# A third couple of small tables read by one-hot products in a recommendation tower

**Profile.** How to read it: one execution, slowest core, us unless ns; L and a number is a source line. 1 busy time by engine, 2 the same in 40 slices (tenths; PEclk the granted TensorE clock), 3 DMA queues, 4 the chain that set the end, 5 groups by cost and what they waited for, 6 DMA issues and landing times.

```text
span 362.1 us, 5079 instructions
## 1 busy us (share of the span) xinstructions
PE 324.5 (90%) x1504; PEld 107.8 (30%) x1504; DVE 291.5 (80%) x284; ACT 148.9 (41%) x1063; POOL 180.6 (50%) x223
## 2 busy tenths in 40 slices
PE   0979969879989899889998979989899999889997
PEld 0323322323323233223333222223233333223232
DVE  1667627897999999999947999999999799996530
ACT  1011000553819547275527645654475417500032
POOL 5787777777777778877673303473203021300000
PEclk9999969998999999999999999999999999999999
DMA  7441514193132122222122011040100100000000
GB/s 219 113 138 24 187 39 141 31 318 116 25 87 84 40 71 77 81 79 72 26 59 66 22 58 60 2 142 5 59 0 2 59 0 2 1 0 2 0 0 0
DMA packets 12356, 22.70 MB, mean 63 GB/s; under 512 B 4405, under 2 KB 4917, under 8 KB 12330
## 3 DMA queue, kind: packets, MB, share of 16 engines
q1 hardware_dynamic: 7722, 17.66, 14.3%
q0 software_dynamic: 4608, 4.73, 6.0%
HBM read 22.38 MB, written 0.00 MB: 62 GB/s over the span
## 4 chain that ended last, share of the span: by engine, by line
PE 69%; POOL 16%; issue 6%; DVE 6%; DMA 2%; ACT 0%; DVEq 0%
PE u_ps L660 26%; PE u_ps L675 18%; POOL kept L400 16%; PE z_ps L692 13%; PE t_ps L698 6%; DVE unit_prod L538 4%; PE u_ps L732 2%; PE t_ps L609 2%; DMA kept<-in_tbl,ids_sb 2%; DVE prod L525 1%; PE u_ps L698 1%; DVE unit_sums L545 1%; DMA ids_sb<-in_ids 1%; PE t_ps L739 1%; PE t_ps L631 0%
## 5 line engine op out<-in xcount | busy, mean ns | idle before, releaser
L525 DVE TENSOR_TENSOR prod<-u_ps,x 128x1024 f32<-128x1024 f32 x120 | 144.0, 1215 | 32.0 <-PE u_ps L660 18.8
L466 ACT ACTIVATE unit_prod<-unit_prod 128x64 f32<-128x64 f32 x512 | 122.9, 242 | 92.9 <-DVE unit_prod L538 92.8
L660 PE MATMUL u_ps<-x,w_pair 64*128 64x512 f32 x480 | 129.1, 633 | 9.3 <-DVE unit_prod L538 7.1
L538 DVE TENSOR_TENSOR unit_prod<-u_ps,kept 128x1024 f32<-128x1024 f32 x80 | 96.6, 1213 | 5.5 <-PE u_ps L675 5.3
L466 ACT ACTIVATION_READ_ACCUMULATOR unit_prod<-unit_prod 128x1 f32 x512 | 96.0, 188 | 0.0
L675 PE MATMUL u_ps<-w_unit,x 64*128 64x512 f32 x320 | 88.4, 629 | 4.6 <-DVE prod L525 3.4
L400 POOL DMA_INDIRECT gathered<-in_tbl,ids_sb x80 | 75.6, 945 | 23.6 <-issue 22.5
L413 POOL TENSOR_TENSOR unit_prod<-unit_prod 128x512 f32<-128x512 f32 (+4 forms) x60 | 36.4, 606 | 87.4 <-DVE unit_prod L538 83.6
L400 POOL DMA_INDIRECT kept<-in_tbl,ids_sb x64 | 65.3, 1020 | 20.8 <-issue 19.2
L660 PEld LDWEIGHTS u_ps<-x,w_pair 64*128 64x128 f32 x480 | 41.3, 190 | 86.8 <-DVE unit_prod L538 34.6
L692 PE MATMUL z_ps<-prod,selector 128*32 128x512 f32 x480 | 57.7, 598 | 0.0
(11 more groups left out here) (30 smaller groups left out, 54.3 us busy)
## 6 DMA issues: line engine op xcount, KB each, us to landing
w_pair<-in_w_pairs SPq DMA_DIRECT2D x15, 512.0 KB, 3.7
w_unit<-in_w_units SPq DMA_DIRECT2D x10, 512.0 KB, 3.2
w_sb<-in_w SPq DMA_DIRECT2D x1, 1792.0 KB, 8.2
gathered<-in_tbl,ids_sb POOLq DMA_INDIRECT x80, 2.4
h_part<-in_ids_t SPq DMA_DIRECT2D x4, 256.0 KB
kept<-in_tbl,ids_sb POOLq DMA_INDIRECT x64, 2.4
z_sb<-in_tbl SPq DMA_DIRECT2D x4, 224.0 KB
w_sb<-in_w SPq DMA_DIRECT2D x1, 512.0 KB, 8.6
```

The source lines that it names most:

```text
L466: last = nc.scalar.activation(product, product, ACT.Copy, accum_out=sums_of(k)[:, side, f:f + 1])
L525: nc.vector.tensor_tensor(prod[:, n % PROD_RING, :, :], u_ps[:, u:u + SIDES, :], by, ALU.mult).then_inc(prod_ready, 1)
L538: nc.vector.tensor_tensor(unit_prod[:, k % UNIT_PROD_RING, :, :], u_ps[:, at:at + SIDES, :], by, ALU.mult).then_inc(prod_ready, 1)
L660: last = nc.tensor.matmul(u_ps[:, SIDES * (s % U_RING) + side, :], w_pair[half, c % W_RING, at * P:(at + 1) * P], x[half, movers[side], :] ...
```

**Old kernel.**

| What | Before |
|---|---|
| Median of 3 runs | 362.86 us |
| Profiled execution, its own time | 363.93 us |
| Its span | 362.1 us |
| PE busy | 324.5 us (90%) |
| DVE (VectorE) busy | 291.5 us (80%) |
| ACT (ScalarE) busy | 148.9 us (41%) |
| POOL (GpSimd) busy | 180.6 us (50%) |
| Mean granted TensorE clock | 0.986 |

**Computes.**

```python
# ids (512, 40), 40 tables of 64 columns: 21 have 1000 rows, the others 1250 to 125000
e = stack([tbl_f[ids[:, f]] for f in range(40)], axis=1)          # 512 x 40 x 64
# for each of the 780 pairs i < j of fields: W is 780 x 64 x 64
z[b, p] = sum_e (e[b, i_p, :] @ W[p])[e] * e[b, j_p, e]            # 512 x 780
h = concatenate([z, dense_ctx], axis=1)                            # 512 x 796
h = maximum(h @ W_top1 + b_top1, 0)                                # 512 x 512
h = maximum(h @ W_top2 + b_top2, 0)                                # 512 x 256
y = h @ W_top3                                                     # 512 x 1
```

**Modification.**

`HOT_COUPLES` gets a third couple, number 4. The six fields of the three couples are tables of 1000 rows. 17 couples are gathered in place of 18. The octets become the couples (1, 3, 5, 6) and (7, 8, 9, 10), where they were (1, 3, 4, 5) and (6, 7, 8, 9). By the functions of the slot lists there are now 128 pair slots and 72 unit slots, 200 in all as before, and the first unit slot is number 24, where it was number 18. The hot couple 4 is filled ahead of slot 8, where the gathered couple 4 was. The broadcast ids of the hot couples need six tiles of 512 and lie in the space of the layer 1 weights (seven tiles), where they lay in `h1_part` (four tiles).

```diff
-HOT_COUPLES = (0, 2)
+HOT_COUPLES = (0, 2, 4)
...
-        hot_ids = h1_part[:, 0:2 * len(HOT_COUPLES), :].rearrange("p (c a) b -> p c a b", a=2).bitcast(I32)
+        hot_ids = w1_sb[:, 0:2 * len(HOT_COUPLES), :].rearrange("p (c a) b -> p c a b", a=2).bitcast(I32)
...
             load_hot(0)
             load_pair_chunk(0)
             load_hot(1)
+            load_hot(2)
```

**Effect.** Faster: a run takes 0.7% less time than it did.

The changed kernel takes 360.53 us in the median of 7 runs (359.93 to 360.76) against 362.77 us (362.55 to 364.72) of the kernel before: a ratio of 0.993, with an interval of 0.9912 to 0.9948; the medians are 2.24 us apart. The time was forecast at 361.3 us, and a gain of over 0.5% with a chance of 0.43. The profiled execution of before (363.93 us) was one of its longer ones, that of after (360.53 us) is a median one, so the two traces differ by 3.6 us of span (362.1 and 358.5 us), some 1.4 us more than the medians.

A forecast was written before the change was run, and what follows sets the result against it. Gather waits were to bound TensorE in the first 83 us, TensorE and VectorE each other behind. Terms -12.3 + 6.5 + 3.8 + about 1 - about 1 gave about -2 us (-1 with some dip): 361.3 us, range 356.5 to 367.

The forecast's parts named there:

- a gain of over 0.5%: Whole kernel: faster by over 0.5%, chance 0.43; within 0.5% had 0.29 and slower by over 0.5% had 0.28.
- all five waits for gathered couples go: First 83 us: TensorE's five waits for gathered couples, 8.9 us in all, were to disappear.
- every later couple lands one place earlier: GpSimd's gather stream: eight gathers fewer move each later couple one slot place forward, which was to end the waits.
- The clock, 3.4 us given back: Two stretches around the longest wait, clock at 0.93 and 0.73: the dip was to go, 0.7 + 2.7 us.
- The one-hot products, +6.5 us net: TensorE: a third one-hot couple costs 7.09 us in place of a transposition of 0.63 us.
- The selector matmuls, +3.8 us: TensorE: eight more pair slots instead of unit slots bring 32 selector matmuls at 0.12 us each.
- The waits for VectorE: About 1 us of new waits from units in bursts of four, about 1 us spared by three fewer unit sums.
- The prediction's sum: Whole kernel: -12.3 + 6.5 + 3.8 + about 1 - about 1, about -2 us; -1 us with part of the dip kept.

**Why the prediction came close, and which of its steps failed.**

The main cause, outright: in the first 83 us TensorE had 8.9 us of waits for gathered couples, and ran at half clock behind the two longest. The change puts 7.1 us of one-hot products and 3.9 us of selector matmuls on TensorE and takes one transposition (0.6 us) away. The one-hot products fall into that waiting time and cost nothing measurable there. The number that shows it: the kernel before, with 32 matmul instructions of the same 7.09 us added at the same place, took 362.54 us, a ratio of 0.9983 (0.9944 to 1.0022). What is left over as a gain, 0.7%, is that no wait for a gather and no half-clock stretch is left before 83 us and that fewer waits for VectorE are left behind it.

Point by point:

- The forecast that all five waits for gathered couples go, 8.9 us: right. None is left.
- The reason given, that every later couple lands one place earlier since eight gathers are gone: this step failed as the reason, since it was not needed. With those eight gathers put back into the changed kernel it took 359.52 us, a ratio of 0.9925, as good as the changed kernel's 0.993, and TensorE waited 0.3 us for gathers. The gathers stand in the stream where they stood before; TensorE asks later, because it has other work. The shorter stream would have been enough too: left out alone in the kernel before it gave 0.9767 (8.5 us less). Each of the two suffices (the products, with the later place of the layer 1 load that is told below), and so they don't add. The forecast came near all the same because its sum needed only that the waits go, whatever ends them; that part is luck.
- The clock, 3.4 us given back: right in size, by another sum. The dip at 50 to 60 us went (0.73 and then 1.00); a second one before, 0.66 at 82 to 87 us, wasn't counted and went as well, worth 0.34 x 5 = 1.7 us; and a new one, 0.72 at 116 to 122 us, took 0.28 x 6 = 1.7 us back. The mean granted clock rose from 0.986 to 0.995. The Trainium skill, "TensorE: Matmul & The Clock Gate", section "HAM oscillation — how this bites in real kernels", says that a wait for a DMA between groups of matmuls lets the clock fall, so that the next group starts slow. The trace agrees: the transposition behind the wait of 3.39 us took 1.09 us and that behind the wait of 2.94 us 0.83 us, where the others took 0.63 to 0.66 us.
- The one-hot products, +6.5 us net: right as an amount of work (23.9 - 16.8 = 7.1 us, less 0.6 us), wrong as a price that is paid next to the gain. It is paid only where the waits are gone for another reason: in the changed kernel, which is without couple 4's gathers, leaving out 28 of the 32 matmul instructions of these products gave 352.75 us, 6.6 us less by the ratios.
- The selector matmuls, +3.8 us: 3.9 us in the trace.
- The waits for VectorE, taken as one microsecond more in bursts and one less for three unit sums: mis-sized. Behind 83.2 us they fell from 13.7 to 9.3 us, 4.4 us less, and one wait of 1.7 us for ScalarE came new, where a couple's copy stood behind a piece of a unit sum whose input VectorE delivered late. The kernel before with 128 pair slots and 72 unit slots, and nothing else of the change, took 362.99 us, a ratio of 1.0021 (0.9992 to 1.005): the new matmuls and the lighter VectorE cancel out.
- Missed: the place of the layer 1 weights' load. It follows the first unit slot, and the change moved that from slot 18 to slot 24. Before, the load ran beside the last gather of couple 8, which took 5.49 us to land against 2.4 us in the median, and TensorE waited 2.94 us for it. In the changed kernel with the eight gathers back, the load moved six slots earlier again took the whole gain away: 365.57 us, a ratio of 1.0058 (1.0013 to 1.0103). Its trace, of its longest execution, has the wait for couple 8 again, 1.90 us behind a gather of 7.04 us, but also 6.2 us of waits ahead of the load, so the price of the meeting itself is not shown. In the changed kernel itself the same move cost nothing, 359.75 us (0.9878, interval 0.9819 to 0.9936), since there couple 8 has landed long before. So the shorter stream is worth nothing that these runs show as the kernel stands, and is its margin if the loads move. The Trainium skill, "DMA: Bandwidth & Descriptors", section "Issuing engines are not separate DMA queues", says that DMAs of all issuing engines run on the same 16 DMA engines and interleave; the trace agrees, with these engines full at 365 GB/s between 78 and 82 us, while the gather was on its way.

The sum of the two traces, in us: waits for gathers -8.9; clock -3.3 (0.9% of 362); one-hot products less the transposition +6.5; selector matmuls +3.9; waits for VectorE behind 83.2 us -4.4, one before it +0.5; a new wait for ScalarE +1.7; the start, where the first one-hot tile comes 0.4 us later, +0.4 (9.44 us against 9.06; two kernels without the extra loads have 9.39 and 9.61, so it need not be of the change). That is -3.6 us, as the spans have it. The prediction's sum was -2; its two mis-sized terms are VectorE's waits and the new wait of ScalarE. That the medians moved by only 2.24 us, near the forecast, while the traces moved by 3.6, is again luck: the trace of before was of a long execution.

What stays open: the loads later and the extra matmuls, both put into the kernel before, gave 362.09 us (0.9968), not the whole of 0.993. The rest was not isolated. It may lie in the slots' order, which these two edits leave as it was. Nor is it shown why the late loads alone gave 1.1 us, 362.17 us, though the wait for couple 8 was gone from their trace. And the moment at which gathers land differs between executions by more than these effects: GpSimd issued a gather in 0.94 us, but one issue took 4.45 us in the trace of the kernel before, 2.86 us with the loads later and 4.84 us with the extra matmuls, three kernels that do not differ up to there, and none over 1.7 us in that of the changed kernel. What sets this off, and how often, was not tested, and one trace of each kernel can't say what it adds to the medians.

**What to carry to other kernels.**

Where an engine waits for a stream, adding work to it in front of the wait and shortening the stream are two ways to end the same wait: price them as the later of two times (when the data lands, when the engine asks), not as a gain and a cost side by side. For each wait, write down both times before and after the change. And follow what is tied to a slot number: a load whose place is counted from the first unit moved with it, and with the gathers put back that place was worth 4.8 us, some 2 us either way.

**What the hardware showed that was not expected.**

- A gather of the same size landed in 2.4 us in the median, in 5.49 us beside bulk loads at 365 GB/s, and in 7.04 us in the longest execution with the gathers back and the load early. With the gathers back, the place of this load decided the sign of the result (0.9925 and 1.0058).
- One issue of a gather on GpSimd took 4.05 to 4.85 us in three traces and 0.94 us as a rule; all gathers behind it came later by the difference.
- A wait of only 1.7 us, amid shorter ones, was followed by a dip of the granted clock to 0.72 over 6 us in the trace of the changed kernel. With the eight gathers of couple 4 put back, the wait of 1.7 us and the dip stand in the trace too, which is of an execution with a mean clock of 0.995; eight of its ten executions had a mean clock of 1.000 and took 358.75 to 360.63 us, while the two with 0.995 took 361.10 and 361.27 us. Whether the eight had the same wait is not shown. The same program thus has the dip in some executions and not in others, for some 1.8 us (361.2 us against 359.4 us in the median of the eight).
